# Expert gates widened by ScalarE and transposed into PSUM, in place of a matmul with a 0/1 matrix

**Profiler page.** How to read it: one execution, slowest core, us unless ns; L and a number is a source line. 1 busy time by engine, 2 the same in 40 slices (tenths; PEclk the granted TensorE clock), 3 DMA queues, 4 the chain that set the end, 5 groups by cost and what they waited for, 6 DMA issues and landing times.

```text
span 1627.6 us, 29257 instructions
## 1 busy us (share of the span) xinstructions
PE 1347.8 (83%) x8672; PEld 1078.7 (66%) x8672; DVE 1364.2 (84%) x4210; ACT 717.4 (44%) x1937; POOL 1064.6 (65%) x1036
## 2 busy tenths in 40 slices
PE   2345577998989888989889888998889898999897
PEld 1335476867767676867668666876668586867564
DVE  2587898989999988999899988999899999998422
ACT  0213334464545435454445535454454645463532
POOL 2777777777767776677757677576757777672000
PEclk9966788999999989999999999999999999999999
DMA  4333434333333333243333334233333433331000
GB/s 132 108 115 97 126 97 126 97 109 119 103 120 107 119 103 115 82 121 105 106 102 105 118 103 130 70 106 116 104 107 102 124 97 109 88 105 36 6 6 9
DMA packets 75343, 160.78 MB, mean 99 GB/s; under 512 B 38688, under 2 KB 40224, under 8 KB 72992
## 3 DMA queue, kind: packets, MB, share of 16 engines
q0 software_dynamic: 49152, 134.28, 28.3%
q1 hardware_dynamic: 26016, 24.39, 4.9%
HBM read 154.09 MB, written 4.51 MB: 97 GB/s over the span
## 4 chain that ended last, share of the span: by engine, by line
PE 32%; DVE 26%; issue 20%; POOL 17%; ACT 2%; DVEq 1%; DMA 1%; SPq 0%; POOLq 0%; ACTq 0%
POOL G L417 17%; PE kv L475 6%; PE ring L600 6%; DVE G L1099 5%; PE pA L443 3%; DVE g L1114 3%; PE pB L530 3%; PE ring L575 3%; PE ring L579 2%; PE ring L588 2%; DVE av L1148 2%; PE ring L602 2%; DVE prodv L1141 1%; DVE states L1219 1%; DVE scores L1127 1%
## 5 line engine op out<-in xcount | busy, mean ns | idle before, releaser
L417 POOL DMA_INDIRECT G<-in_fm_rows,idx x1024 | 1057.3, 1033 | 411.2 <-issue 307.7
L475 PE MATMUL kv<-wkv,sT 128*128 128x128 f32 x2048 | 294.8, 304 | 162.5 <-DVE prodv L1141 154.3
L475 PEld LDWEIGHTS kv<-wkv,sT 128*128 128x128 f32 x2048 | 272.0, 214 | 197.9 <-DVE prodv L1141 103.9
L1099 DVE TENSOR_TENSOR G<-G,w 128x512 f32<-128x512 f32 x432 | 292.2, 682 | 34.5 <-DMA G<-in_fm_rows,idx 34.4
L823 ACT ACTIVATE a<-ring,b 128x384 f32<-128x384 f32 x288 | 166.6, 580 | 182.4 <-PE ring L579 117.0
L769 ACT ACTIVATE G<-G,w 128x64 f32<-128x64 f32 x640 | 161.0, 335 | 178.3 <-DMA G<-in_fm_rows,idx 178.3
L760 ACT ACTIVATE sT<-tbank 128x512 f32<-128x512 f32 x256 | 137.0, 586 | 112.2 <-PE tbank L464 112.0
L1114 DVE TENSOR_TENSOR g<-G 128x512 f32<-128x512 f32 x256 | 173.9, 682 | 0.4 <-ACT G L769 0.4
L575 PE MATMUL ring<-X,w 128*128 128x384 f32 x288 | 125.0, 543 | 36.2 <-DVE a L1324 12.8
L464 PE MATMUL tbank<-ident,g 128*128 128x128 f32 x1024 | 137.4, 278 | 18.1 <-DVE g L1114 18.0
L464 PEld LDWEIGHTS tbank<-ident,g 128*128 128x128 f32 x1024 | 120.8, 146 | 33.9 <-DVE g L1114 20.7
(11 more groups left out here) (134 smaller groups left out, 2080.7 us busy)
## 6 DMA issues: line engine op xcount, KB each, us to landing
qc<-in_qcorn SPq DMA_DIRECT2D x16, 1024.0 KB, 5.6
G<-in_fm_rows,idx POOLq DMA_INDIRECT x1024
out<-fin SPq DMA_DIRECT2D x32, 96.0 KB
corner_w<-in_wtab SPq DMA_DIRECT2D x1, 1024.0 KB, 7.0
out<-fin SPq DMA_DIRECT2D x16, 64.0 KB
w<-in_w_in SPq DMA_DIRECT2D x2, 192.0 KB, 2.5
H<-in_txt SPq DMA_DIRECT2D x16, 19.2 KB
out<-fin SPq DMA_DIRECT2D x16, 19.2 KB
```

Source lines behind the costliest of these rows:

```text
L417: nc.gpsimd.indirect_dma_start(out=G[:, t, k * 4 * CH:(k + 1) * 4 * CH], out_offset=None, in_=fm_rows, in_offset=bass.IndirectOffsetOnAxis ...
L475: mm = nc.tensor.matmul(kv[:, k, :], sT[t % 2][:, k, :], wkv[:], start=True, stop=True)
L1099: V.tensor_tensor(view, view, w4[par][:, t, 4 * k:4 * (k + PIECE)].unsqueeze(2).to_broadcast([P, 4 * PIECE, CH]), ALU.mult).then_inc(g_wei ...
```

**Timings so far.**

- time, median of 3 (range): 1633.73 us (1630.78 to 1636.91)
- the profiled execution: time, span: 1630.18 us, 1627.6 us
- mean granted TensorE clock: 0.956 of full speed
- TensorE matmul / weight load busy: 1347.8 us (83%) / 1078.7 us (66%)
- VectorE busy: 1364.2 us (84%)
- ScalarE busy: 717.4 us (44%)
- GpSimd busy: 1064.6 us (65%)
- the chain that ended last, by engine: PE 32%, DVE 26%, issue 20%, POOL 17%, ACT 2%
- gate matmuls L588, 288 passes: 119.7 us busy, 508 ns mean

**Reference program.**

```python
rh = relu(features @ router_w1 + router_b1)
expert_logits = softmax(rh @ router_w2 + router_b2)
top_w, top_i = top_k(expert_logits, 2)
routing_weights = softmax(top_w)
h1 = relu(einsum('bsd,edh->bseh', features, expert_w1) + expert_b1)
h2 = relu(einsum('bseh,ehf->bsef', h1, expert_w2) + expert_b2)
expert_out = einsum('bsef,efo->bseo', h2, expert_w3) + expert_b3
sel = take_along_axis(expert_out, top_i[:, :, :, None], axis=2)
combined = sum(sel * routing_weights[..., None], axis=2)
```

**Patch.** The constant `sel` is gone. ScalarE copies each token's six gates to `gwide`, 64 times each, a chunk at a time (`widen_gates`). For a gate bank TensorE transposes three 128 x 128 tiles of `gwide` into it, where it multiplied `sel` and `gT`. The turn of the narrow gates and the move to `gT` stay, for the bias product, which now waits for `gT` itself. In ScalarE's stream the copy of chunk 0 stands ahead of the move of the turned gates of chunk 0 and of the exponential of slot 5; those of chunks 1 and 2 stand behind the moves of chunks 1 and 2.

```diff
+        gwide = sb("gwide", [P, TOKT, EXPERTS, CH])
...
             def spread_gates(b, f, c, pairs):
 
-                pe.wait_ge(gT_ready, f * CHUNKS + c + 1)
+                pe.wait_ge(wide_ready, f * CHUNKS + c + 1)
                 for m in pairs:
                     use = (f"gate{c}", m)
                     ring_free(b, *use)
-                    nc.tensor.matmul(ring[:, bank(*use), 0:CW], sel[:, m, :], gT[:, c * CW:(c + 1) * CW],
-                                     start=True, stop=True).then_inc(full_of(*use), 1)
+                    for j in range(CT):
+                        mm = nc.tensor.transpose(ring[:, bank(*use), j * P:(j + 1) * P],
+                                                 gwide[:, c * CT + j, 2 * m:2 * m + 2, :].rearrange("p e c -> p (e c)"), ident[:])
+                    mm.then_inc(full_of(*use), 1)
 
             def experts_down(b, f, c):
...
                 pe.wait_ge(read_of(f"gate{c}", PAIRS - 1), reads(f, f"gate{c}", PAIRS - 1))
+                pe.wait_ge(gT_ready, f * CHUNKS + c + 1)
...
+            def widen_gates(f, c):
+                use = (f"gate{c}", PAIRS - 1)
+                act.wait_ge(gates_ready, f + 1)
+                if due(f):
+                    act.wait_ge(full_of(*use), fulls(f - 1, *use))
+                tiles = slice(c * CT, (c + 1) * CT)
+                nc.scalar.activation(gwide[:, tiles], gates[:, tiles, 0:EXPERTS].unsqueeze(3).to_broadcast([P, CT, EXPERTS, CH]),
+                                     ACT.Copy).then_inc(wide_ready, 1)
+
...
                 if t == 5 and E:
+                    widen_gates(f, 0)
                     move_gates(f, 0)
...
                 if t == 5 and E:
                     move_gates(f, 1)
                     move_gates(f, 2)
+                    widen_gates(f, 1)
+                    widen_gates(f, 2)
```

More of the change, by code:

```diff
@@ L130, in build @@
           lnb_in, wo2_in, bo2_in, a_in, h0_in, bst_in, cst_in, mt_in, rw1_in, rb1_in, rw2_in,
-          w1_in, b1_in, w2_in, b2_in, w3_in, b3_in, sel_in, out):
+          w1_in, b1_in, w2_in, b2_in, w3_in, b3_in, out):
     with ExitStack() as ctx:
@@ L167, in build @@
         b3 = sb("b3", [P, NW])
-        sel = sb("sel", [P, PAIRS, P])
         SAMPLING_CONSTS = [(corner_w, wtab), (wqo, wqo_in), (bo1, bo1_in), (lng, lng_in), (lnb, lnb_in),
@@ L173, in build @@
                   (mt, mt_in), (rw1, rw1_in), (rb1, rb1_in), (rw2, rw2_in), (w1, w1_in), (b1, b1_in),
-                  (w2, w2_in), (b2, b2_in), (w3, w3_in), (b3, b3_in), (sel, sel_in)]
+                  (w2, w2_in), (b2, b2_in), (w3, w3_in), (b3, b3_in)]
         qc = sb("qc", [P, 2, QUERIES])
@@ L323, in build @@
         gT_ready = sem("gT_ready")
+        wide_ready = sem("wide_ready")
         out_done = [sem(f"out_done{k}") for k in range(CHUNKS)]
@@ L1473, in _constants @@
     reftab = np.broadcast_to(pix, (TILES, P, HEADS, 2)).reshape(TILES, P, OFFSETS).transpose(1, 0, 2)
-    sel = np.zeros((P, PAIRS, P), np.float32)
-    for e in range(EXPERTS):
-        sel[e, e // 2, (e % 2) * CH:(e % 2 + 1) * CH] = 1.0
     return {
@@ L1481, in _constants @@
         "rank_in": np.broadcast_to(np.arange(EXPERTS, 0, -1, dtype=np.float32), (P, EXPERTS)),
-        "sel_in": sel,
     }
```

**Effect.** The edit saved 1.0% of the run time.

The changed kernel took 1618.25 us (median of 5 runs, 1616.76 to 1621.21) against 1635.68 us for the kernel before in the same series (5 runs, 1630.78 to 1636.91): ratio 0.990, 95% interval 0.9881 to 0.992. The profiled execution took 1618.25 us, its span is 1616.2 us; the span before was 1627.6 us, so the two traces differ by 11.4 us.

What follows compares the result with a forecast made beforehand. No single engine bounds the kernel; the chain of waits alternates between VectorE, pacing the attention, and TensorE stretches. Sum: 1633.7 - 10 (banks on the chain) - 4 (VectorE's waits) + 4 (ScalarE's copies) = 1624 us, range 1606 to 1642.

Steps and rivals of the forecast that it cites:

- The direction and the range: Whole kernel: 1606 to 1642 us; faster by over 0.5% 0.52, within 0.5% 0.30, slower 0.18.
- 0.75 us a batch over 13 batches, 10 us, from two gate banks on the chain of waits: TensorE's gate banks: two of nine per batch lie on the chain, and shortening them gives 10 us over 13 batches.
- 0.3 to 0.45 us: Each TensorE gate bank: two 384-column passes removed, three transposes added, so shorter by this much; 43 to 65 us over 144 banks.
- VectorE's waits for gate banks, another 4 us: VectorE waits for gate banks 13.3 us in 540; some of this shrinks, giving another 4 us.
- ScalarE's copies, 1.05 us each, charged with 4 us: 48 copies of 1152 elements on ScalarE, 51 us in all, mostly hidden; 4 us charged, program's end included.

**Why the time fell by more than was forecast, and for another reason.**

The forecast was 1624 us, a gain of 10 us; the time was 1618.25 us. The direction and the range held. The mechanism did not, and that the number came out near is luck.

**The main cause is where TensorE's loop begins in its instruction stream.** Batches 4 to 13 run as a loop of five rounds of two batches, so TensorE jumps back four times. Before the change it stopped after each jump for 1.63 to 2.90 us, 9.4 us in all, after the first pass of the first matmul, with nothing to wait for. The change has more instructions ahead of the loop and moves its first instruction by 28 places. With 28 idle instructions put ahead of the loop and the gates left as matmuls, the stop vanished and the kernel took 1617.43 us against 1631.58, ratio 0.9906, the same as the whole change (0.990). With the changed gates and the loop moved by another 228 places, 256 in all, it took 1628.05 us and the stop was there again. Moved by 256 places, the kernel before kept the stop and took 1632.4 us. The batches behind a jump became 14.5 us shorter, more than the stops themselves; TensorE's lower clock around the longer stop, below, goes with the rest, and no run separates it.

The profile shows the fetches. The queue table of the trace before, 593 to 594 us and 598 to 599 us, around the first jump (packets, MB, share of 16 engines):

```profile
q8 instruction: 1, 0.02, 10.8%
...
q8 instruction: 1, 0.02, 6.8%
```

The first matmul's first pass starts at 596.63 us, between the two packets, and the rest of it at 600.54 us, behind the second; the page gives this queue 82 packets and 1.34 MB, 16 KB each. After the change the two packets fall in 597 to 598 and 601 to 602 us, and TensorE runs from 600.69 us without a stop, ahead of the second. By this reading the packet with the loop's first instructions then holds all that it needs meanwhile. That a packet's arrival ends the stop is read from this order and from the shifts of 28 and 256, not from a semaphore. The Trainium skill, Runtime: NRT & Kernel Launch, section Instruction fetch mechanics, says that an engine's code is refilled in blocks of 16 KiB, 256 instructions, that a taken branch to a place outside its window waits for a fetch, and that crossing a block's end is mostly hidden. The 16 KB packets and the two shifts, 28 and 256, agree; if the stop is that of a block's end close behind the jump, this end was not hidden here, at 1.63 to 2.90 us.

**The step that failed: 0.75 us a batch over 13 batches, 10 us, from two gate banks on the chain of waits.** That two banks of a batch lie on the chain is so, in a batch without a jump too: in batch 4 they stand there for 0.81 and 0.65 us. That a shorter bank gives its time back is what failed. TensorE's busy time in this batch fell from 80.19 to 78.00 us, 0.24 us a bank where 0.3 to 0.45 us was forecast, and the batch stayed at 88.8 us, as other work beside the banks ends hardly earlier. The chain at the first of the two, before and after (start us, us, what):

```profile
418.73 0.81 PE ring L588 x2
419.54 1.76 PE pA L443 x16
421.30 1.90 PE kv L475 x16
```

```profile
424.85 0.66 DVE prodv L1157
425.64 2.05 PE kv L476 x16
```

The next projection (`kv`) came straight behind TensorE's own work before, and waits for VectorE's product after. At the second bank:

```profile
482.96 0.33 PE pB L566 x3
483.29 0.65 PE ring L588 x2
483.94 1.29 PE pB L530 x10
```

```profile
487.35 0.34 PE pB L567 x3
487.71 0.50 ACT gT L815
488.25 1.35 PE pB L531 x10
```

The bank ran beside ScalarE's move of the turned gates, which now ends last: from the gate turn to the mixer's matmuls (`pB`, third line) it takes 0.90 us in place of 0.98. With most of a bank's length put back, by five transposes instead of three, the loop's ten batches took 904.5 us, no more than the changed kernel's 908.0, and the kernel 1615.36 us.

The stretch that the 0.75 us came from, 752 to 870 us, had the cause in it: a line "784.76 1.94 issue" between two passes of one matmul, with one of the two banks right behind it. It was passed over for the busy rows beside it. "Issue" made up 20% of the whole chain.

**VectorE's waits for gate banks, another 4 us:** they hardly shrank, 13.3 us in 540 before and 12.8 us in 530 after. Behind batch 13, at the end of the program, they fell from 38.8 to 33.7 us, but that stretch took 292.4 us before, 289.8 after, and about 295 with the same gates and the loop moved. No gain of this term is shown.

**ScalarE's copies, 1.05 us each, charged with 4 us:** they took 1.153 us. A batch without a jump took 88.8 us with them and without, although ScalarE was busy 3 us longer. That they would be hidden was right for these batches, and the charge too high there; what they cost at the end of the program no run separates.

**What stays open.** Where both have the stop, the changed gates (loop moved by 256 places) were still 0.24% faster than the kernel before (ratio 0.9976, 0.9954 to 0.9997), about 4 us, of which 1 us is in the stops of the profiled executions (8.4 us in four, against 9.4). Where neither has it, they gained nothing over the old gates (ratios 0.990 and, with the 28 idle instructions, 0.9906; the intervals overlap almost wholly). Some of the shorter banks may be worth something just behind a stop; no run isolates it. The changed kernel also loses 4.5 us up to the end of batch 3. In batch 3 TensorE waits 2.28 us for a ScalarE result, where it waited 1.11 us before; the kernel with the old gates and 28 idle instructions waits 2.34 us there, so it is not from the wide copies alone, and it was not followed further.

**What to carry to other kernels.**

Before a gain is put down to an operation, split the trace by loop round: if all of it lies in the batches behind a jump, look for "issue" time inside a group of instructions that waits for nothing. An edit that changes the number of instructions ahead of a loop can move the time by 1% without any of its work mattering, so set beside it the old kernel with as many idle instructions. And a piece on the chain gives its time back only as far as the work beside it ends earlier: here two banks stood on the chain of every batch that was looked at, and the chain went over to VectorE and to ScalarE when they became shorter. So look at what would end next to last before its whole length is counted.

**What the runs showed of the hardware that was not expected.**

Behind a jump back two engines stop: VectorE idles 2.66 us before and 2.80 us after at the first jump, ahead of its first product and with nothing to wait for, and TensorE's second stop comes on top, since it waits for VectorE first. TensorE's clock falls from full speed, 2.4 GHz, to 1.2 GHz while it waits there (before: 1.00 in 592.5 to 595.5 us, 0.56 in 595.5 to 598.5, 0.50 in 598.5 to 601.5). From the last sample turn to the gate bank, around the first jump, the granted clock averaged 0.64 of full speed with the second stop and 0.78 without, by the windows view, before and after (us of the stretch, busy us of PE, PEld, DVE, ACT, POOL with counts, granted clock, DMA share, GB/s):

```profile
592.70:603.90 11.20, 5.38 (x15) 2.82 (x14) 6.00 (x21) 3.35 (x10) 8.62 (x9) 0.64 0.39 110
```

```profile
596.70:604.30 7.60, 4.61 (x17) 2.52 (x14) 4.75 (x18) 3.69 (x12) 5.77 (x7) 0.78 0.41 115
```

The end of the program differs in its clock too: 0.52 in the last 9 us of the changed kernel, 0.98 in the last 7 us before, and the same six passes of the last projection (L600 before, L604 after) take 1.49 us there in place of 0.83. TensorE had waited for other engines three times just ahead of it, for 0.76, 0.42 and 1.16 us; what brought the clock down was not followed.

And idle instructions are not free in bulk: 228 of them at the head of TensorE's stream put the changed kernel's first matmul off from 12.38 to 26.23 us. With 85 there and 143 in a later idle stretch it began at 12.42 us.
